# Eight-core cross-attention stack: bias rows in two buffers, requested a stage ahead, and the residual sum moved behind the first scores

## The chip, the cores and the metric

The kernel runs on the 8 cores of one Trainium2 chip. The batch has 8 members and each core computes one of them, alone: no core talks to another. Every core has a TensorE (matrix products into PSUM banks), a VectorE and a ScalarE (element by element), a GpSimd (POOL), and queues that start DMA transfers; each engine runs its own list of instructions in order, and semaphores hold them together. The metric is the device time in microseconds of the slowest core.

## The reference

Four layers of cross attention are run on x (112 x 512 for each batch member) against a context ctx (375 x 512), all in float32:

```
L0, L3:  q = x Wq + bq;  k, v = [ctx; x] Wkv + bkv          (16 heads of 32, masked)
         a = softmax(q k^T / 32) v;  a = a Wo + bo + x
         out = gelu(rmsnorm(a) W1 + b1) W2 + b2 + x
L1:      twice: x = x + attention(layernorm(x), ctx) Wo + bo  (16 heads of 128, one extra key and value)
         x = x + gelu(layernorm(x) W1 + b1) W2 + b2
L2:      x = x + attention(layernorm(x), ctx) Wo + bo;  x = x + gelu(layernorm(x) W1 + b1) W2 + b2
```

Every "+ bo + x" and "+ b2 + x" is a bias row of 512 numbers, the same for all 112 rows of x, and the residual x. There are nine of them (`ADDS`).

## The kernel before

The order of all work is one list, `PLAN`, written out by `make_plan`. Each engine walks the same list and issues its own part of every item, in that order; an item that doesn't concern an engine is skipped by it. So the position of an item in the list sets the order on each engine's queue, and nothing else does.

The five attention blocks are L0 (group 0), L1a (groups 1 to 4), L1b (groups 5 to 8), L2 (group 9) and L3 (group 10); a group is 512 columns of the weights. Four MLPs stand behind L0, L1b, L2 and L3. Products that need more than one pass split their operands into a high and a low part: ScalarE writes the high part, VectorE the difference (`lo_of`, L862), and TensorE makes three matmuls (L541 to L543). The weights come in units of 128 x 2048 through 12 slots of `raw`/`wsp`, requested by SP in the order of their use.

Between two blocks stands `boundary(i)`: `add` i (the product in bank `O_B` plus `xb`, which is x + bias row, prepared earlier), `layernorm` i (statistics on VectorE, the power -0.5 on GpSimd at L527, the scaling on VectorE at L984 or L986), `turn_h` (TensorE transposes to `hT`, L660; ScalarE and VectorE copy two quarters each), and then `resid` i + 1: the sum `xb` = x + bias row i + 1 for the next `add`, on VectorE at L960. Items in `between` come ahead of `turn_h`; items in `behind` come last. Behind boundaries 1, 2 and 4 stand the query (matmuls L583, biased on ScalarE, split chunk by chunk on VectorE at L916 and L862), and `first_scores` (matmuls L599, minimum L928 or L931, exponential L781, normalisation L939 and L943), then a value tile. Behind boundary 1 also the split of a weight unit. Behind boundary 5 stands a value tile, and behind boundary 6 the split of x, the query and two key chunks; `first_scores(10)` follows it in the list.

GpSimd walks the list too. For `resid` i it waits until sum i - 1 has been made (semaphore `residual`), since there is one buffer, and issues the DMA that spreads bias row i over 112 partitions (L523). It does so behind its power of the same boundary, which stands ahead of it in the list. For the first `norm` of each group of L1 it requests the value bias row `V<-vrow` (L534). Boundary 6 has no normalisation (kind "turn").

The MLP (`mlp`) runs four units u: `fc1` (L672, gelu on ScalarE at L824, cast and split on VectorE at L1015 and L862), the split of `w2`, and `fc2` (L541 to L543), which waits for both.

Of the kernel before, what the change touches and what calls it, by code (L numbers as in the profile page):

```python
# [23 lines left out]
ALU = mybir.AluOpType  # L24
# [3 lines left out]
B, LQ, LC, D = 8, 112, 375, 512  # L28
P = 128
# [37 lines left out]
ADDS = ["L0.bo", "L0.b2", "L1a.bo", "L1b.bo", "L1.b2", "L2.bo", "L2.b2", "L3.bo", "L3.b2"]  # L67
# [18 lines left out]
def make_plan():  # L86
# [13 lines left out]
    def put(*items):  # L100
        plan.extend(items)
# [83 lines left out]

    def boundary(i, between=(), behind=()):

        put(("add", i), ("layernorm", i), *between, ("turn_h", i), ("resid", i + 1), *behind)

    def first_scores(g):  # L190

# [15 lines left out]
    put(("values", 0, 2), ("values", 0, 3))  # L207
    wide_attention(0, [(1, c) for c in range(GC)], [both(("o", 0)), both(("v", 1))], [("values", 1, 0)], [("values", 1, 1)])
    boundary(0, [("values", 1, 2)])
    mlp(0, [("k", 2)])  # L210
    boundary(1, [("keys", 2, 0)], [*both(("v", 2)), ("query", 1), *first_scores(1), ("values", 2, 0)])

    head_attention(1, ("k", 3), (), 1, 1)
    for g in (2, 3):
        head_attention(g, ("k", g + 2))
    head_attention(4, ("k", 6), [("values", 5, 0)])
    boundary(2, [("values", 5, 1)], [("query", 5), *first_scores(5), ("values", 5, 2)])
    for g in (5, 6, 7):
        head_attention(g, ("k", g + 2))
# [139 lines left out]
def program(nc, ctx_d, xt_d, x_d, w_d, vec_d, rows_d, value_rows_d, mask_int_d, mask_bool_d, out_d):  # L359
    with ExitStack() as st:  # L360
        def sb(name, shape, dt=F32):
            return st.enter_context(nc.sbuf_tensor(name, shape, dt))

        def sem(name):
            return st.enter_context(nc.semaphore(name))
# [20 lines left out]
        value_rows = flat[:, 4 * LX + 440:4 * LX + 440 + 2 * GF].rearrange("p (a f) -> p a f", a=2)  # L386
        x = sb("x", [P, D])
        xb = sb("xb", [P, D])
        brow = sb("brow", [P, D])
        hT = sb("hT", [P, KC, LQ])  # L390
        mask_i = sb("mask_i", [P, LX])
        mask_b = sb("mask_b", [P, LC])
# [8 lines left out]


        raw_in = [[sem(f"unit_in{i}_half{h}") for h in range(2)] for i in range(SLOTS)]
        vec_in, xt_in, x_in, mask_i_in, mask_b_in, rows_in, brow_in = (
            sem(n + "_in") for n in ("vectors", "x_t", "x", "mask_int", "mask_bool", "value_rows", "bias_row"))
        vrow_in = [sem(f"value_bias_in{i}") for i in range(2)]
        out_done = sem("out_stored")
        const = sem("constants")
# [9 lines left out]
        added, residual, n_stat, normed, h_dve, g_hi, g_split, prepared, mask_clear, masks = (  # L418
            sem(n) for n in ("added", "residual_prepared", "norm_step", "normed", "turned_h_high_half", "gelu_hi", "gelu_split",
                             "prepared", "masks_cleared", "masks_prepared"))  # L420
# [6 lines left out]
        def raw_of(unit):  # L427
            return raw[:, HOME[unit][0], :]
# [52 lines left out]
        @block.sync  # L481
        def _(sp):
            for unit in UNITS:
                slot, old = HOME[unit]
                if old is not None:
                    sp.wait_ge(*slot_free(old))
                for piece, arrived in enumerate(raw_in[slot]):
                    if unit[0] == "ctx":
                        ks = slice(2 * piece, 2 * piece + 2)
                        rows = raw_of(unit)[:, 0:KC * LP].rearrange("p (k t) -> p k t", k=KC)  # L490
                        sp.dma_start(rows[:, ks, 0:LC], ctx_d[:, ks, :]).then_inc(arrived, 16)
                        continue
                    half = slice(piece * WT // 2, (piece + 1) * WT // 2)
                    sp.dma_start(raw_of(unit)[:, half], w_d[WEIGHTS.index(unit)][:, half]).then_inc(arrived, 16)
                if unit == ("k", 0):

                    sp.dma_start(mask_i[0:LQ, 0:LC].bitcast(I32), mask_int_d.broadcast_to([LQ, LC])).then_inc(mask_i_in, 16)
                    sp.dma_start(x[0:LQ, :], x_d).then_inc(x_in, 16)
                    sp.dma_start(prob[0:LQ, 7, :].bitcast(U8)[:, 0:LC], mask_bool_d.broadcast_to([LQ, LC])).then_inc(mask_b_in, 16)
                    sp.dma_start(value_rows[0:8, 0, :], value_rows_d[0]).then_inc(rows_in, 16)  # L500
                    sp.dma_start(value_rows[0:8, 1, :], value_rows_d[1]).then_inc(rows_in, 16)
            sp.wait_ge(added, len(ADDS))
            sp.dma_start(out_d, x[0:LQ, :]).then_inc(out_done, 16)
            sp.wait_ge(out_done, 16)


        @block.gpsimd
        def _(pool):
            pool.memset(raw_of(("ctx", 0))[:, 0:KC * LP].rearrange("p (k t) -> p k t", k=KC)[:, :, LC:LP], 0.0).then_inc(const, 1)
            pool.memset(zero[:], 0.0).then_inc(const, 1)  # L510
            pool.memset(ident[:], 0.0).then_inc(const, 1)
            pool.memset(minus_half[:], -0.5).then_inc(const, 1)
            pool.wait_ge(const, 4)
            pool.affine_select(out=ident[:], in_=ident[:], compare_op=ALU.not_equal, fill=1.0, base=0,
                               pattern=[[-1, P]], channel_multiplier=1).then_inc(const, 1)
            for item in PLAN:
                if item[0] == "resid":
                    i = item[1]
                    if i == 0:
                        pool.wait_ge(x_in, 16)  # L520
                    else:
                        pool.wait_ge(residual, i)
                    pool.dma_start(brow[0:LQ, :], rows_d[i:i + 1, :].broadcast_to([LQ, D])).then_inc(brow_in, 16)  # L523
                elif item[0] == "layernorm" and NORMS[item[1]][0] != "turn":
                    n = POWERED.index(item[1]) + 1
                    pool.wait_ge(variance, n)
                    pool.tensor_tensor(rstd[0:LQ, 0:1], rstd[0:LQ, 0:1], minus_half[0:LQ, :], ALU.pow).then_inc(powered, 1)  # L527
                elif item[0] == "norm" and item[2] == 0 and OF[item[1]].kind == "bias":

                    g = item[1]  # L530
                    pool.wait_ge(prepared, 2)
                    if g >= 2 and OF[g - 2].kind == "bias":
                        pool.wait_ge(pv_mm, NTH["attended", g - 2, GC - 1] + 1)
                    pool.dma_start(V[119:120, g % 2, 2, :], vrow[g - 1:g, :]).then_inc(vrow_in[g % 2], 16)  # L534
# [3 lines left out]
        def _(pe):  # L538
# [80 lines left out]
            def pv(item, g, c, t=0):  # L619
                L = OF[g]  # L620
                done = NTH["attended", g, c]
                if t == 0 and done > 0:
                    pe.wait_ge(o_split, done)
                if L.kind == "bias":
                    pe.wait_ge(*turn_done(("turn", g, c)))
                    pe.wait_ge(*values_done(g, 2))
                    pe.wait_ge(vrow_in[g % 2], 16 * ((g + 1) // 2))
                    for t, (_, m) in enumerate(L.tiles):
                        last = pe.matmul(PV_B[:, 0:LQ], V[0:m, g % 2, t, c * P:(c + 1) * P], PT[0:m, CHUNK[g, c] % 2, t * LQ:(t + 1) * LQ],  # L629
                                         start=t == 0, stop=t == 2)  # L630
                else:
                    m, final = L.tiles[t][1], t == len(L.tiles) - 1
                    pe.wait_ge(*turn_done(("turn", g, c, t)))
                    pe.wait_ge(*values_done(g, t))
                    for j in range(L.nh):
                        r = slice(j * L.dh, (j + 1) * L.dh)
                        last = pe.matmul(PV_B[r, 0:LQ], V[0:m, g % 2, t, c * P + j * L.dh:c * P + (j + 1) * L.dh],
                                         turned[0:m, t, j * LQ:(j + 1) * LQ], start=t == 0, stop=final)
                    if not final:
                        return  # L640
                last.then_inc(pv_mm, 1)
# [217 lines left out]
        def _(dve):  # L859
# [91 lines left out]
            def resid(item, i):  # L951

                if i >= len(ADDS):
                    return
                dve.wait_ge(brow_in, 16 * (i + 1))
                if i == 0:
                    dve.wait_ge(x_in, 16)
                else:
                    dve.wait_ge(added, i)
                dve.tensor_tensor(xb[0:LQ, :], x[0:LQ, :], brow[0:LQ, :], ALU.add).then_inc(residual, 1)  # L960

            def add(item, i):
                dve.wait_ge(*read_done(LAST_PRODUCT[i]))
# [168 lines left out]
```

## Time and profile before

| | us |
|---|---|
| median of 3 runs | 569.54 (569.08 to 573.68) |
| the profiled execution | 569.39 |
| its span, slowest core (7) | 567.6 |
| spans of the eight cores | 561.5 to 567.6 |
| TensorE busy | 508.1 (90%) |
| VectorE busy | 310.0 (55%) |
| ScalarE busy | 294.7 (52%) |
| GpSimd busy | 14.5 (3%) |

The span runs from the first to the last instruction on the slowest core; the device time has 1.8 us more around it. An engine's busy share is a mean over stages: TensorE's 10% of idle time lies in certain places, above all at the boundaries. A row of a timeline gives the start in us from the span's start, the busy time in us, the engine, the line, the operation with what it writes and reads, the number of instructions merged, and in brackets how long the engine sat idle before it and what ended that.

### The profile page before, as it was taken

Reading aid. Unit: us, or ns where it says so; the run is one execution under the profiler, and the core shown is the slowest. Engines: PE = TensorE matmul, PEld = TensorE weight load, DVE = VectorE, ACT = ScalarE, POOL = GpSimd, SP = SyncE. Lnnn points to the kernel's source line nnn. Section 1 sums busy time; section 2 is a strip of 40 time slices with the busy share of each in tenths; the row PEclk is TensorE's granted clock in tenths of the full one; section 3 lists DMA queues with packets and bytes.
Section 4 is the critical chain, followed back from the end, with each engine's and each line's share of the span. In section 5 each row is a group of like instructions: output and inputs, shape, how many; then the busy total and the mean of one; then the engine's idle time right before and its main releaser. Section 6 shows DMA issues by size and latency. Waiting matters only on the chain.

```text
span 567.6 us, 8825 instructions; the slowest of 8 cores (561.5 to 567.6 us)
## 1 busy us (share of the span) xinstructions
PE 508.1 (90%) x3224; PEld 431.2 (76%) x3224; DVE 310.0 (55%) x681; ACT 294.7 (52%) x634; POOL 14.5 (3%) x33
## 2 busy tenths in 40 slices
PE   3899997976989999969999999989688998988697
PEld 3667676865879999858989899888555797865596
DVE  1566924644465656744565656565357265376363
ACT  2437836451565656723565656464357365376361
POOL 0000000010000000010000000000000100000000
PEclk9889999987999999997999999999877999987899
DMA  8997049990240726490090908479920089620000
GB/s 186 286 303 245 0 101 262 303 252 6 50 174 1 210 88 199 139 245 27 1 291 6 282 16 249 173 249 298 321 79 2 18 244 296 217 75 1 18 1 17
DMA packets 24281, 84.19 MB, mean 148 GB/s; under 512 B 3088, under 2 KB 3968, under 8 KB 24240
## 3 DMA queue, kind: packets, MB, share of 16 engines
q1 hardware_dynamic: 22976, 81.17, 47.0%
q0 software_dynamic: 976, 2.08, 1.3%
q8 instruction: 28, 0.46, 0.4%
q10 hardware_dynamic: 288, 0.37, 0.3%
q14 instruction: 13, 0.11, 0.1%
HBM read 83.37 MB, written 0.23 MB: 147 GB/s over the span
## 4 chain that ended last, share of the span: by engine, by line
PE 70%; DVE 14%; DMA 8%; ACT 5%; issue 2%; SPq 1%; POOL 1%; ACTq 0%
PE bank L541 14%; PE bank L543 13%; PE bank L542 13%; PE bank L672 9%; PE bank L599 6%; DMA brow<-bias_rows 6%; DVE wsp L862 5%; PE bank L583 5%; PE bank L616 5%; PE bank L629 3%; ACT wsp L722 2%; DMA raw<-weights 2%; DVE prob L943 2%; DVE prob L931 2%; ACT prob L781 1%
## 5 line engine op out<-in xcount | busy, mean ns | idle before, releaser
L862 DVE TENSOR_TENSOR wsp<-raw,wsp 128x1024 fp32r<-128x1024 f32 x98 | 117.3, 1223 | 35.4 <-ACT wsp L722 35.1
L722 ACT ACTIVATE wsp<-raw 128x1024 fp32r<-128x1024 f32 x98 | 100.2, 1056 | 16.9 <-PE bank L543 14.3
L541 PE MATMUL bank<-ctx,wsp 128*128 128x376 f32 (+1 forms) x176 | 65.1, 370 | 1.9 <-DVE wsp L862 1.9
L599 PE MATMUL bank<-K,Q 32*112 32x488 f32 (+2 forms) x240 | 51.6, 412 | 15.9 <-DVE Q L862 12.6
L672 PEld LDWEIGHTS bank<-hT,raw 128*128 128x128 f32 x512 | 61.7, 200 | 4.6 <-issue 3.7
L672 PE MATMUL bank<-hT,raw 128*128 128x112 f32 x512 | 62.1, 283 | 3.0 <-ACT hT L723 3.0
L542 PE MATMUL bank<-ctx,wsp 128*128 128x376 f32 (+1 forms) x176 | 61.5, 349 | 0.0
L543 PE MATMUL bank<-ctx,wsp 128*128 128x376 f32 (+1 forms) x176 | 61.4, 349 | 0.0
L541 PE MATMUL bank<-wsp,ctx 128*128 128x512 f32 (+3 forms) x140 | 59.6, 426 | 0.2 <-DVE wsp L862 0.2
L583 PE MATMUL bank<-hT,raw 128*128 128x112 f32 x352 | 47.8, 301 | 11.8 <-DMA hT<-x_t 9.1
L542 PE MATMUL bank<-wsp,ctx 128*128 128x512 f32 (+3 forms) x140 | 57.4, 410 | 0.0
L543 PE MATMUL bank<-wsp,ctx 128*128 128x512 f32 (+3 forms) x140 | 57.3, 410 | 0.0
L583 PEld LDWEIGHTS bank<-hT,raw 128*128 128x128 f32 x352 | 46.3, 215 | 12.8 <-issue 12.0
L722 ACT ACTIVATE V<-bank 128x512 f32<-128x512 f32 (+3 forms) x35 | 21.0, 599 | 63.3 <-PE bank L543 63.3
L599 PEld LDWEIGHTS bank<-K,Q 32*112 32x112 f32 (+1 forms) x240 | 30.7, 193 | 27.1 <-DVE Q L862 13.2
L616 PE MATMUL bank<-ident,prob 112*128 112x112 f32 (+3 forms) x272 | 40.1, 280 | 8.7 <-DVE prob L943 8.5
L616 PEld LDWEIGHTS bank<-ident,prob 112*128 112x128 f32 (+3 forms) x272 | 32.2, 153 | 16.8 <-issue 13.1
L541 PEld LDWEIGHTS bank<-ctx,wsp 128*128 128x128 f32 x176 | 33.6, 191 | 6.3 <-issue 4.8
L781 ACT ACTIVATE prob<-prob,low 112x488 f32<-112x488 f32 (+1 forms) x48 | 31.7, 664 | 11.7 <-DVE low L931 11.5
L863 DVE SCALAR_TENSOR_TENSOR K<-bank,vec,K 128x375 fp32r<-128x375 f32 (+2 forms) x44 | 27.5, 624 | 14.4 <-ACT K L723 14.4
L543 PEld LDWEIGHTS bank<-ctx,wsp 128*128 128x128 f32 x176 | 33.9, 193 | 1.3
L542 PEld LDWEIGHTS bank<-ctx,wsp 128*128 128x128 f32 x176 | 33.9, 193 | 1.0
(87 smaller groups left out, 721.0 us busy)
## 6 DMA issues: line engine op xcount, KB each, us to landing
raw<-weights SPq DMA_DIRECT2D x152, 512.0 KB, 7.3
brow<-bias_rows POOLq DMA_DIRECT2D x9, 224.0 KB, 7.3
raw<-ctx_t SPq DMA_DIRECT2D x2, 375.0 KB, 10.3
hT<-x_t ACTq DMA_DIRECT2D x1, 224.0 KB, 8.1
x<-x_rows SPq DMA_DIRECT2D x1, 224.0 KB, 13.2
out<-x SPq DMA_DIRECT2D x1, 224.0 KB, 2.4
mask_i<-mask_int SPq DMA_DIRECT2D x1, 164.1 KB, 13.2
vec<-vectors ACTq DMA_DIRECT2D x1, 138.0 KB, 9.4
```

Source lines behind the costliest of these rows:

```text
L541: pe.matmul(out, lhs(HI), rhs(HI), start=start, stop=False)
L542: pe.matmul(out, lhs(HI), rhs(LO), start=False, stop=False)
L543: return pe.matmul(out, lhs(LO), rhs(HI), start=False, stop=stop)
L583: last = pe.matmul(half_bank((T_B, Q_B), c), w[:, k, c * P:(c + 1) * P], hT[:, k, :], start=k == H_ORDER[0], stop=k == H_ORDER[-1])
L599: last = pe.matmul(S_B[S_USERS.index(user) % 2][0:LQ, 0:L.cols], Q[r, a, c * LQ:(c + 1) * LQ], K[r, slot, b, 0:L.cols], start=(a, b) == (H ...
L616: last = pe.transpose(b[0:m, n * LQ:(n + 1) * LQ], prob[0:LQ, score_row(g, SCORE[g, c] + j), t0:t0 + m], ident[0:LQ, 0:LQ])
L629: last = pe.matmul(PV_B[:, 0:LQ], V[0:m, g % 2, t, c * P:(c + 1) * P], PT[0:m, CHUNK[g, c] % 2, t * LQ:(t + 1) * LQ], start=t == 0, stop=t ...
L672: last = pe.matmul(b[:, c * LQ:(c + 1) * LQ], w[:, k, c * P:(c + 1) * P], hT[:, k, :], start=k == H_ORDER[0], stop=k == H_ORDER[-1])
L722: return act.activation(dst, src, ACT.Copy, scale=scale)
L781: act.activation(row, src, ACT.Exp, bias=low[0:LQ, n % 8:n % 8 + 1], scale=-1.0, accum_out=den[0:LQ, n % 8:n % 8 + 1]).then_inc(s_exp, 1)
L862: return dve.tensor_tensor(dst, src, hi.bitcast(F32), ALU.subtract)
L863: return dve.scalar_tensor_tensor(dst, src, bias, hi.bitcast(F32), ALU.add, ALU.subtract)
```

## The change

There are two bias-row buffers instead of one, each with a semaphore of its own. Row 0 and row 1 are both requested at the first `resid`; from then on GpSimd requests row i + 1 at `resid` i, where it requested row i before, and it waits for the same thing (sum i - 1 made), which frees the buffer that row i + 1 goes to. In `boundary` the item `resid` moves behind `behind`: on every engine's list it now comes after the query, the first scores and the value tile (boundaries 1, 2 and 4), after the value tile (5), and after the query and two key chunks (6). At boundaries 0, 3 and 7 `behind` is empty and the order stays. VectorE's sum waits for the semaphore of its buffer and otherwise does the same.

```diff
     def boundary(i, between=(), behind=()):
-        put(("add", i), ("layernorm", i), *between, ("turn_h", i), ("resid", i + 1), *behind)
+        put(("add", i), ("layernorm", i), *between, ("turn_h", i), *behind, ("resid", i + 1))
...
-        brow = sb("brow", [P, D])
+        brow = sb("brow", [P, 2, D])
...
+        brow_in = [sem(f"bias_row_in{i}") for i in range(2)]
...
                     if i == 0:
                         pool.wait_ge(x_in, 16)
+                        pool.dma_start(brow[0:LQ, 0, :], rows_d[0:1, :].broadcast_to([LQ, D])).then_inc(brow_in[0], 16)
                     else:
                         pool.wait_ge(residual, i)
-                    pool.dma_start(brow[0:LQ, :], rows_d[i:i + 1, :].broadcast_to([LQ, D])).then_inc(brow_in, 16)
+                    if i + 1 < len(ADDS):
+                        pool.dma_start(brow[0:LQ, (i + 1) % 2, :], rows_d[i + 1:i + 2, :].broadcast_to([LQ, D])).then_inc(brow_in[(i + 1) % 2], 16)
...
-                dve.wait_ge(brow_in, 16 * (i + 1))
+                dve.wait_ge(brow_in[i % 2], 16 * (i // 2 + 1))
...
-                dve.tensor_tensor(xb[0:LQ, :], x[0:LQ, :], brow[0:LQ, :], ALU.add).then_inc(residual, 1)
+                dve.tensor_tensor(xb[0:LQ, :], x[0:LQ, :], brow[0:LQ, i % 2, :], ALU.add).then_inc(residual, 1)
```

## Rows read from the trace of the kernel before

**Rows 1.** The page, part 4, chain that ended last, by line

```profile
PE bank L541 14%; PE bank L543 13%; PE bank L542 13%; PE bank L672 9%; PE bank L599 6%; DMA brow<-bias_rows 6%; DVE wsp L862 5%; PE bank L583 5%; PE bank L616 5%; PE bank L629 3%; ACT wsp L722 2%; DMA raw<-weights 2%; DVE prob L943 2%; DVE prob L931 2%; ACT prob L781 1%
```

**Rows 2.** Tile of bias rows: sums (ns), idle ahead, landing

```profile
L960 DVE TENSOR_TENSOR xb<-x,brow x9: 681/692/693, 38.1 to 537.2; 112x512 f32<-112x512 f32 x9
...
  DMA brow<-bias_rows: 33.1, 7
...
DMA to landing us min/median/max: 3.5/7.3/9.3
```

**Rows 3.** TensorE waits, core 7 (us in total, times, longest us)

```profile
PE bank L599 <- DVE Q L862: 12.6, 3, 5.7
```

**Rows 4.** Timeline, core 7, first MLP (start, us, instruction, [idle before <-releaser])

```profile
89.16 7.37 PE L672 MATMUL bank<-hT,raw 128*128 128x112 f32 x64 [1.47 <-ACT hT L723]
...
93.00 1.09 ACT L824 ACTIVATE prob<-bank,vec 128x112 f32<-128x112 f32 x4 [3.64 <-PE bank L672]
...
95.18 0.69 DVE L960 TENSOR_TENSOR xb<-x,brow 112x512 f32<-112x512 f32 x1 [6.87 <-DMA brow<-bias_rows]
...
98.11 0.46 PE L541 MATMUL bank<-wsp,hidden 128*112 128x512 f32 x1 [1.58 <-DVE wsp L862]
```

**Rows 5.** Timeline, core 7, into layer L1a

```profile
121.42 5.42 PE L583 MATMUL bank<-hT,raw 128*128 128x112 f32 x32 [0.44 <-ACT hT L723]
...
125.01 0.60 ACT L723 ACTIVATE prob<-bank,vec 128x112 f32<-128x112 f32 x2 [1.51 <-PE bank L583]
...
129.06 0.69 DVE L960 TENSOR_TENSOR xb<-x,brow 112x512 f32<-112x512 f32 x1 [7.34 <-DMA brow<-bias_rows]
...
132.51 1.28 PE L599 MATMUL bank<-K,Q 128*112 128x376 f32 x3 [5.67 <-DVE Q L862]
...
138.70 0.68 PE L599 MATMUL bank<-K,Q 128*112 128x376 f32 x3
...
139.42 0.55 DVE L928 TENSOR_REDUCE low<-bank 112x1 f32<-112x376 f32 x1 [3.19 <-PE bank L599]
```

**Rows 6.** Timeline, core 7: the next value tile and scores, at the full clock

```profile
142.17 0.48 PE L541 MATMUL bank<-wsp,ctx 128*128 128x512 f32 x1
...
145.03 0.68 PE L599 MATMUL bank<-K,Q 128*112 128x376 f32 x3
```

**Rows 7.** Timeline, core 7, into layer L1b

```profile
255.60 1.28 PE L599 MATMUL bank<-K,Q 128*112 128x376 f32 x3 [4.53 <-DVE Q L862]
...
261.69 0.68 PE L599 MATMUL bank<-K,Q 128*112 128x376 f32 x3
```

**Rows 8.** Timeline, core 7, into layer L2

```profile
408.68 1.28 PE L599 MATMUL bank<-K,Q 32*112 32x376 f32 x6 [2.42 <-DVE Q L862]
...
416.47 0.93 PE L616 MATMUL bank<-ident,prob 112*128 112x112 f32 x8
```

**Rows 9.** Windows, core 7 (length; busy of five engines; PEclk; DMA share; GB/s)

```profile
122.00:123.00 1.00, 1.00 (x6) 1.00 (x6) 0.00 (x0) 1.00 (x2) 0.00 (x0) 0.50 0.97 299
...
254.00:262.00 8.00, 6.40 (x17) 5.12 (x18) 3.34 (x12) 0.78 (x3) 0.00 (x0) 0.57 0.29 111
```

**Rows 10.** Cores: span and mean granted clock

```profile
core 4: 566.0 us, clock 0.937
...
core 7: 567.6 us, clock 0.946
```

**Rows 11.** TensorE waits, core 4

```profile
PE bank L599 <- DVE Q L862: 11.6, 3, 6.1
```

**Rows 12.** Timeline, core 4, TensorE, into layer L1a

```profile
131.26 1.28 PE L599 MATMUL bank<-K,Q 128*112 128x376 f32 x3 [6.11 <-DVE Q L862]
...
137.24 0.68 PE L599 MATMUL bank<-K,Q 128*112 128x376 f32 x3
```

**Rows 13.** Timeline, core 4, TensorE, into layer L1b

```profile
253.45 1.28 PE L599 MATMUL bank<-K,Q 128*112 128x376 f32 x3 [3.87 <-DVE Q L862]
...
258.19 0.68 PE L599 MATMUL bank<-K,Q 128*112 128x376 f32 x3
```

More of the change, by code:

```diff
@@ L403, in program @@
         raw_in = [[sem(f"unit_in{i}_half{h}") for h in range(2)] for i in range(SLOTS)]
-        vec_in, xt_in, x_in, mask_i_in, mask_b_in, rows_in, brow_in = (
-            sem(n + "_in") for n in ("vectors", "x_t", "x", "mask_int", "mask_bool", "value_rows", "bias_row"))
+        vec_in, xt_in, x_in, mask_i_in, mask_b_in, rows_in = (
+            sem(n + "_in") for n in ("vectors", "x_t", "x", "mask_int", "mask_bool", "value_rows"))
+        brow_in = [sem(f"bias_row_in{i}") for i in range(2)]
         vrow_in = [sem(f"value_bias_in{i}") for i in range(2)]
```

## The prediction

> **What bounds the kernel now.** I read the page's chain of work first. TensorE's matmul lines fill it, VectorE is second, and one transfer stands out: the bias rows' DMA holds 6% of the span, about 34 us [rows 1]. Then I read the view of that tile: nine sums of 0.69 us, ahead of which VectorE sat idle for 33.1 us in seven waits, and a landing time of 3.5 to 9.3 us after the request [rows 2]. The reader is to see that the 0.69 us is cheap and the wait is not. Then TensorE's own waits, because only what TensorE loses reaches the end: 12.6 us of its idle time end with the split of the query on VectorE (L862), in three waits of up to 5.7 us [rows 3]. So of VectorE's 33.1 us less than half is passed on. The timelines say where.
>
> GpSimd asks for a row only behind the reciprocal deviation of the same boundary, so the row comes after normalisation, transposes and turn are done. VectorE stands at L960 and can't take what is queued behind it: the split of the first query chunk, on which the first scores wait, or in the MLP the split of the first gelu tile and of w2, on which fc2 waits.
>
> **What each boundary loses (core 7, the slowest).**
>
> *Boundary 0, into the first MLP.* fc1 for two units runs from 89.16 for 7.37 us, to 96.53. The sum starts at 95.18, behind 6.87 us of idle; fc2 starts at 98.11, behind 1.58 us [rows 4]. The gelu is done at 94.09, and the sum keeps VectorE until 95.87. With the row there its cast and the splits start up to 1.7 us sooner, and fc2 starts as fc1 ends. Term: 1.6 us.
>
> *Boundary 1, into L1a.* The query matmuls run from 121.42 to 126.84. ScalarE's first query chunks are there from 125.01 on, so the split could be ready at about 125.9. It isn't, since the row comes at 129.06; then follow the sum and two weight splits, and the scores start at 132.51, 5.67 us late [rows 5]. Sum, weight splits and query split take 132.51 - 129.06 = 3.45 us together; VectorE stood idle for 7.34 us ahead of them, and the weight splits fit in there, before ScalarE's first chunk. What is late next is the end of TensorE's own query, at 126.84. Term: 5.7 us.
>
> *Boundary 2, into L1b*: 4.53 us [rows 7]. *Boundary 4, into L2*: 2.42 us [rows 8]. These three add up to the 12.6 us of [rows 3].
>
> *The other boundaries.* Boundaries 3, 5 and 7 lead into MLPs: VectorE waits there too (the rest of its seven waits), but under fc1 and a value tile that TensorE has queued; it isn't kept waiting. Boundary 6 had its row in time. All four: nothing.
>
> Waits removed on core 7: 1.6 + 12.6 = 14.2 us.
>
> **The clock term.** TensorE's idle time is followed by work at the half level, 1.2 GHz: the granted clock averages 0.57 over 254 to 262 [rows 9], where the scores of L1b had waited 4.53 us. From the first scores to the next ones, three score matmuls and twelve value matmuls, TensorE takes 138.70 - 132.51 = 6.19 us at L1a and 261.69 - 255.60 = 6.09 us at L1b [rows 5, 7]. At 2.4 GHz the twelve value matmuls take 145.03 - 142.17 = 2.86 us [rows 6], and the three score matmuls, busy 0.68 us with their overlap, about 0.5: 3.4 us. So 2.8 and 2.7 us come back if the clock stays up. At L2 the stretch from 408.68 to the first turn at 416.47 is 7.8 us [rows 8], partly a softmax chain on VectorE and ScalarE that no TensorE clock shortens; I take 1.0 us of it. Sum 6.5 us, if no idle time is left in front. The lower bound is nothing: at 122 to 123 the clock was 0.50 too [rows 9], in the query, when TensorE had had only the short idles around the transposes, the last of 0.44 us [rows 5]; so a fall needs no long wait.
>
> [...]
>
> **What is added and moved.** One more row is requested at the start, on GpSimd, which then has nothing else due; later each request stands at the same kind of place, one row further on. What stands in front of it on GpSimd is the value-row DMA of the coming group; each request waits for a sum one boundary back, long done. From request to use there is now a whole stage, the shortest about 30 us (the first two sums behind the start lie 129.06 - 95.18 = 34 us apart [rows 4, 5]), against a landing of at most 9.3 us [rows 2]. The number of transfers stays nine.
>
> Four sums, 0.69 us each, move behind the first scores. At L1a VectorE idles 3.19 us just there, waiting for the next scores [rows 5], and the value tile in front of those scores stands at L1b and L2 too; that hides the sum. Without this cover each would cost 0.69. Into L3 the list puts it between a key split and the minimum of the first scores. Bounds: nothing (VectorE has idle time there, or TensorE has other work queued) to 0.69 us; TensorE has a key chunk between its first and second scores, so I stay nearer to nothing and take 0.2. Splits and sums keep their durations.
>
> A faster TensorE asks for weights sooner. The DMA engines are nearly full at 122 to 123 (share 0.97), but at 0.29 over 254 to 262 [rows 9], and none of the waits above is for weights. I cost that at nothing; if it is wrong, the first MLP pays.
>
> **The sum.** Core 7: 567.6 - 14.2 - 6.5 + 0.2 = 547.1 us. But the time is that of the slowest of eight cores, and core 4 gains less: 566.0 us [rows 10], with waits of 11.6 us [rows 11] and none in the first MLP. Its clock term is 5.98 - 3.4 = 2.6, 4.74 - 3.4 = 1.3 and about 0.5 at L2, half of core 7's: 4.4 us [rows 12, 13]. 566.0 - 11.6 - 4.4 + 0.2 = 550.2 us. The profiled execution took 569.39 us for a span of 567.6, 1.8 more, and lies 0.15 below the median shown, so the same offset holds: 552.0 us, 3.1% less.
>
> **Rivals.**
>
> *The clock doesn't come back.* The stalls go, but the short idles around the transposes let the clock fall near the first scores anyway. For it: the half clock at 122 to 123. Against it: what falls in 254 to 262 does so behind a wait of 4.53 us that is gone. Core 4 is then at 566.0 - 11.6 + 0.2 = 554.6, the run at 556.4 us. Chance 0.20.
>
> *More half clock goes than I count.* Later stretches at half clock (in L2 and L3) shift and shrink with the new phase, and the slowest core is at core 7's 547.1 or lower: 545 to 549. For it: mean clocks of 0.937 and 0.946 [rows 10] leave 2 x 0.063 x 566.0 = 71 and 2 x 0.054 x 567.6 = 61 us at half clock, of which my terms count 9 and 13. Against it: nothing in the change touches their idle gaps. Chance 0.08.
>
> *VectorE becomes the bound after the boundary.* The moved sum delays the minimum ahead of the next exponentials at each of four places, and a slice of the removed wait turns up there: 4 x 0.69 = 2.8 us on top of the clock rival, 559 us. Against it: the idle time of 3.19 us. Chance 0.04.
>
> *The rows are still late,* because GpSimd's request stands behind one of its waits for TensorE. All waits stay and the sums cost up to 2.8 us: 570 to 572. Against it: no such wait stands between the request and its use a boundary later. Chance 0.02.
>
> *Slower, by the clock.* Removing idle time could leave TensorE in a pattern of short gaps that holds 1.2 GHz longer in the attention of L2 and L3. Half clock costs half its length, so the waits' gain of 14.2 us is eaten from 28 us more of it on, 40% more than core 4's 71: about 574 us at 38 us more. Chance 0.02.
>
> **How the numbers follow.** Forecast 0.64, the rivals 0.20, 0.08, 0.04, 0.02 and 0.02. Predicted: 552.0 us. The low end, 547, takes in core 7's 547.1 + 1.8 = 548.9 and half of the second rival; the high end, 558, is past the 556.4 of the first. About 0.15 is left out. A measurement of this kernel can tell about 1% (5.7 us) from no change: faster than 563.8 us 0.95, within it 0.03, slower 0.02.
>
> **What would show it.** Right: VectorE no longer waits for the bias rows; TensorE's wait for the query split drops from 12.6 us to under 1; fc2 of the first MLP starts without a gap; from first to second scores L1a and L1b take 3.4 us; the bias rows leave the chain; mean clocks rise to about 0.96. Wrong: a wait of the first scores for something else, such as the key split or weights; PEclk at 0.5 at the first scores; a gap ahead of the first turn of L3.

## The result: 551.3 us, 3.3% less than before

The changed kernel takes 551.27 us (median of five runs) against 569.08 (five runs on the same chip), a ratio of 0.9673 with an interval of 0.9638 to 0.9709. Predicted were 552.0 us, 547 to 558. The profiled execution took 549.31 us; its slowest core is core 5.

The page of the changed kernel, part 4: the chain that ended last, by engine and by line. It answers to [rows 1].

```profile
PE 60%; issue 26%; DVE 5%; ACT 5%; DMA 2%; SPq 1%; POOL 0%; POOLq 0%
PE bank L544 12%; PE bank L546 12%; PE bank L545 11%; PE bank L675 9%; PE bank L586 5%; PE bank L602 4%; PE bank L619 3%; PE bank L632 3%; DVE wsp L865 2%; DMA raw<-weights 2%; ACT prob L784 1%; ACT wsp L725 1%; ACT L721 1%; PE bank L640 1%; DVE prob L934 1%
```

The bias rows' DMA, 6% of the chain before, is gone from it, and no line takes its place: the work in the chain is mostly TensorE's matmuls, with a little of the weight splits (L865, L725). The 26% of "issue" (2% before) are nearly all two steps, of 53.6 and 81.7 us, in which the chain follows GpSimd back over time in which the profile shows nothing that it waited for. TensorE was busy meanwhile, so there the chain says nothing of what bounds the kernel. Core 5, the tile of the bias rows, which answers to [rows 2], and TensorE's two waits that matter here, of which the second answers to [rows 3]:

```profile
L963 DVE TENSOR_TENSOR xb<-x,brow x9: 680/683/686, 35.5 to 515.4; 112x512 f32<-112x512 f32 x9
...
  DMA x<-x_rows: 17.4, 1
...
DMA to landing us min/median/max: 3.6/7.6/10.5
```

```profile
PE bank L619 <- DVE prob L946: 8.5, 8, 2.3
...
PE bank L602 <- DVE Q L865: 0.2, 1, 0.2
```

The sum still takes 0.68 us and a row still lands 3.6 to 10.5 us after its request, median 7.6. The transfer is no faster; it's only early now. The idle time that remains ahead of a sum is the first one's, for x. What the query split costs TensorE fell from 12.6 us to 0.2. TensorE's largest wait behind the start is now that of the first turns in the wide attention, for the normalised probabilities (L946): 8.5 us on core 5 and on core 7, where it was 8.5 before too.

### Core 7, milestone by milestone

Core 7, timeline of the changed kernel, TensorE: fc1 and fc2 of the first MLP, then query, first scores and next scores of L1a and of L1b, then query, first scores and first turn of L2. They answer to [rows 4, 5, 7, 8].

```profile
86.80 8.97 PE L675 MATMUL bank<-hT,raw 128*128 128x112 f32 x64 [1.49 <-ACT hT L726]
95.68 0.45 PE L544 MATMUL bank<-wsp,hidden 128*112 128x512 f32 x1
```

```profile
118.99 3.79 PE L586 MATMUL bank<-hT,raw 128*128 128x112 f32 x32 [0.44 <-ACT hT L726]
123.02 0.77 PE L602 MATMUL bank<-K,Q 128*112 128x376 f32 x3 [0.23 <-DVE Q L865]
...
126.40 0.68 PE L602 MATMUL bank<-K,Q 128*112 128x376 f32 x3
```

```profile
234.96 3.79 PE L586 MATMUL bank<-hT,raw 128*128 128x112 f32 x32 [0.44 <-ACT hT L726]
238.52 0.74 PE L602 MATMUL bank<-K,Q 128*112 128x376 f32 x3
...
241.90 0.68 PE L602 MATMUL bank<-K,Q 128*112 128x376 f32 x3
```

```profile
382.71 5.42 PE L586 MATMUL bank<-hT,raw 128*128 128x112 f32 x32 [1.02 <-ACT hT L726]
388.07 0.77 PE L602 MATMUL bank<-K,Q 32*112 32x376 f32 x6
...
395.04 0.93 PE L619 MATMUL bank<-ident,prob 112*128 112x112 f32 x8
```

And two rows of the kernel before, core 7, the queries of L1b and L2, needed beside them:

```profile
247.27 3.80 PE L583 MATMUL bank<-hT,raw 128*128 128x112 f32 x32 [0.43 <-ACT hT L723]
```

```profile
402.47 3.79 PE L583 MATMUL bank<-hT,raw 128*128 128x112 f32 x32 [1.03 <-ACT hT L723]
```

| core 7 | before | after | lead | gained here | predicted |
|---|---|---|---|---|---|
| fc1, first MLP | 89.16 | 86.80 | 2.36 | 2.36 | 0 |
| fc2, first MLP | 98.11 | 95.68 | 2.43 | 0.07 | 1.6 |
| query, L1a | 121.42 | 118.99 | 2.43 | 0 | 0 |
| second scores, L1a | 138.70 | 126.40 | 12.30 | 9.87 | 5.7 + 2.8 = 8.5 |
| query, L1b | 247.27 | 234.96 | 12.31 | 0.01 | 0 |
| second scores, L1b | 261.69 | 241.90 | 19.79 | 7.48 | 4.5 + 2.7 = 7.2 |
| query, L2 | 402.47 | 382.71 | 19.76 | -0.03 | 0 |
| first turn, L2 | 416.47 | 395.04 | 21.43 | 1.67 | 2.4 + 1.0 = 3.4 |
| end | 567.6 | 546.4 | 21.2 | -0.2 | -0.2 |

Behind the first MLP nothing is gained between the places that the prediction named, and all at them; 2.36 us are gained ahead of it, at no such place. From first to second scores core 7 takes 3.38 us at L1a and at L1b (6.19 and 6.09 before). It is so on all eight cores: 4.7 to 6.2 us at either place before, 3.4 now. Four rows differ from the forecast by more than a microsecond, the first of them ahead of the first boundary and the others by TensorE's clock:

- *fc1 and fc2.* Before, fc1 took 7.37 us and fc2 came 1.58 us after its end. Now fc2 starts as fc1 ends, as predicted; but fc1 takes 8.97 us, since it runs partly at half clock. The wait is gone and the time isn't.
- *L1a.* The query took 5.42 us before, partly at half clock, and takes 3.79 now: 1.6 us that no term counted.
- *L2.* The reverse: the query took 3.79 us before and takes 5.42 now. That hands back 1.6 of the 2.4 us of the wait removed. The stretch from first scores to first turn went from 7.79 to 6.97 us: 0.8, where 1.0 was predicted.

The 2.36 us ahead of fc1 lie before the first boundary: the input landed 0.2 us sooner, and the two stretches at half clock of before, at 19 to 22 and 33 to 35, aren't there. So core 7's total is near the forecast partly by luck: 2.4 us that nobody forecast, and 1.4 too much at L1a, stand against 1.5 us missing in the first MLP and 1.7 at L2.

### Core 4 and the clock

Cores: span and mean granted clock of the changed kernel, which answers to [rows 10].

```profile
core 4: 543.8 us, clock 0.969
core 5: 547.5 us, clock 0.956
...
core 7: 546.4 us, clock 0.963
```

The prediction had core 4 last, at 550.2 us. It is the first, at 543.8. Its windows from 28 to 36 us, before and after, and its fc1 of the first MLP, before and after (window columns as in [rows 9]):

```profile
28.00:36.00 8.00, 6.89 (x24) 5.23 (x25) 6.31 (x22) 4.18 (x10) 0.00 (x0) 0.79 0.99 284
```

```profile
28.00:36.00 8.00, 6.86 (x34) 4.80 (x31) 5.87 (x11) 4.56 (x9) 0.00 (x0) 1.00 1.02 290
```

```profile
89.13 9.00 PE L672 MATMUL bank<-hT,raw 128*128 128x112 f32 x64 [1.47 <-ACT hT L723]
```

```profile
90.66 7.37 PE L675 MATMUL bank<-hT,raw 128*128 128x112 f32 x64 [1.48 <-ACT hT L726]
```

Core 4's fc1 went from 9.00 to 7.37 us, core 7's from 7.37 to 8.97, each behind the same wait of 1.5 us. The place of this stretch isn't a property of the kernel. Counted in windows of one microsecond, core 4 had 75 with a granted clock under 0.8 before and 35 after; 11 of the 40 that went lie at L1a and L1b, where the prediction put them. At L2 its query took 5.42 us before and 3.80 after, the opposite of core 7's; and behind L2's first turn, at 413.76 before and 395.39 after, where 420 to 436 had been at half clock, core 4 gained another 22.2 - 18.4 = 3.8 us. Half clock from 400 to 411 is left there.

Core 4's milestones: the first wait for a weight split, before and after; the second scores of L1a and of L1b after ([rows 12, 13] have them before); L2's first turn, before and after.

```profile
17.18 0.46 PE L541 MATMUL bank<-ctx,wsp 128*128 128x488 f32 x1 [1.82 <-DVE wsp L862]
```

```profile
19.71 0.74 PE L544 MATMUL bank<-ctx,wsp 128*128 128x488 f32 x1 [3.77 <-DVE wsp L865]
...
128.66 0.68 PE L602 MATMUL bank<-K,Q 128*112 128x376 f32 x3
...
244.17 0.68 PE L602 MATMUL bank<-K,Q 128*112 128x376 f32 x3
```

```profile
413.76 0.93 PE L616 MATMUL bank<-ident,prob 112*128 112x112 f32 x8
```

```profile
395.39 0.96 PE L619 MATMUL bank<-ident,prob 112*128 112x112 f32 x8 [1.07 <-DVE prob L946]
```

Its lead over before is 8.6 us at L1a's second scores, 14.0 at L1b's, 18.4 at L2's first turn and 22.2 at the end. So it gained 8.6 us up to L1a's second scores, where 8.7 were forecast; 5.4 for 5.2 to L1b's; 4.4 for 2.1 to L2's first turn; and 3.8 for nothing behind it. It came 1.5 us later to fc1 than before, behind the longer wait for the first weight split, and the fc1 at full clock made up for that. The late first split isn't the change's: in the runs below it is there in kernels of either kind.

### The profile page after: what moved, and what is told of

The parts are those of the page before. It is cut to its first block, busy times and chain, and to the rows that moved or that the text cites. A ratio compares the mean times of both kernels' runs of the same rounds, so it can differ in the third digit from the quotient of the medians.

```text
span 547.5 us, 8826 instructions; the slowest of 8 cores (543.8 to 547.5 us)
## 1 busy us (share of the span) xinstructions
PE 502.3 (92%) x3224; PEld 427.6 (78%) x3224; DVE 309.8 (57%) x681; ACT 294.4 (54%) x634; POOL 14.5 (3%) x33
## 4 chain that ended last, share of the span: by engine, by line
PE 60%; issue 26%; DVE 5%; ACT 5%; DMA 2%; SPq 1%; POOL 0%; POOLq 0%
PE bank L544 12%; PE bank L546 12%; PE bank L545 11%; PE bank L675 9%; PE bank L586 5%; PE bank L602 4%; PE bank L619 3%; PE bank L632 3%; DVE wsp L865 2%; DMA raw<-weights 2%; ACT prob L784 1%; ACT wsp L725 1%; ACT L721 1%; PE bank L640 1%; DVE prob L934 1%
## 5 line engine op out<-in xcount | busy, mean ns | idle before, releaser
L865 DVE TENSOR_TENSOR wsp<-raw,wsp 128x1024 fp32r<-128x1024 f32 x98 | 117.3, 1223 | 36.1 <-ACT wsp L725 35.9
L725 ACT ACTIVATE wsp<-raw 128x1024 fp32r<-128x1024 f32 x98 | 100.2, 1056 | 15.1 <-PE bank L546 12.7
L544 PE MATMUL bank<-wsp,ctx 128*128 128x512 f32 (+3 forms) x140 | 57.6, 412 | 0.2 <-DVE wsp L865 0.2
L546 PE MATMUL bank<-wsp,ctx 128*128 128x512 f32 (+3 forms) x140 | 55.7, 398 | 0.0
L545 PE MATMUL bank<-wsp,ctx 128*128 128x512 f32 (+3 forms) x140 | 55.6, 397 | 0.0
L602 PE MATMUL bank<-K,Q 32*112 32x488 f32 (+2 forms) x240 | 49.6, 397 | 3.3 <-DVE low L934 2.5
L725 ACT ACTIVATE V<-bank 128x512 f32<-128x512 f32 (+3 forms) x35 | 21.0, 599 | 58.8 <-PE bank L546 58.8
L602 PEld LDWEIGHTS bank<-K,Q 32*112 32x112 f32 (+1 forms) x240 | 29.2, 183 | 13.9 <-issue 6.2
L544 PEld LDWEIGHTS bank<-ctx,wsp 128*128 128x128 f32 x176 | 33.7, 192 | 6.9 <-issue 5.1
L827 ACT ACTIVATE prob<-bank,vec 128x112 f32<-128x112 f32 x64 | 17.5, 361 | 33.1 <-PE bank L675 33.1
L546 PEld LDWEIGHTS bank<-ctx,wsp 128*128 128x128 f32 x176 | 34.0, 193 | 1.2
## 6 DMA issues: line engine op xcount, KB each, us to landing
mask_i<-mask_int SPq DMA_DIRECT2D x1, 164.1 KB, 12.3
```

The costliest lines, as they stand in the source:

```text
L544: pe.matmul(out, lhs(HI), rhs(HI), start=start, stop=False)
L545: pe.matmul(out, lhs(HI), rhs(LO), start=False, stop=False)
L546: return pe.matmul(out, lhs(LO), rhs(HI), start=False, stop=stop)
L602: last = pe.matmul(S_B[S_USERS.index(user) % 2][0:LQ, 0:L.cols], Q[r, a, c * LQ:(c + 1) * LQ], K[r, slot, b, 0:L.cols], start=(a, b) == (H ...
L725: return act.activation(dst, src, ACT.Copy, scale=scale)
L827: last = act.activation(gelu[:, u % 2, c * LQ:(c + 1) * LQ], b[:, c * LQ:(c + 1) * LQ], function, bias=vec[:, at:at + 1])
```

## The experiments

Theory: TensorE loses the waits for the query split (and for the gelu split) because the row comes late, and pays a second time in clock after each; the sum's own place and duration don't matter. Rivals: the place is what brings the gain; the waits alone are the price, and the clock changed by chance; VectorE becomes the bound next.

### One part alone: two buffers, the sum where it was

```diff
- put(("add", i), ("layernorm", i), *between, ("turn_h", i), *behind, ("resid", i + 1))
+ put(("add", i), ("layernorm", i), *between, ("turn_h", i), ("resid", i + 1), *behind)
```

> The changed kernel with the sum back ahead of the queries and first scores: only the two buffers and the early requests stay. Theory (what cost time is the lateness of the row; the place of the sum matters only while it is late): VectorE never waits for a row, the sum's 0.69 us lies in its idle time between the transposed copies and the first query chunk, and the time is that of the changed kernel, 551 us, ratio to before 0.966 to 0.971. Rival (the move does the work at L1a, L1b and L2, since VectorE is then free for the query split): most of the 12.6 us of query waits return, 560 us or more, ratio 0.985 to 0.99.

Measured: 550.74 us, ratio 0.967 (0.9633 to 0.9707), the same as with both parts. Its timeline, core 4, into L1a:

```profile
121.66 0.68 DVE L963 TENSOR_TENSOR xb<-x,brow 112x512 f32<-112x512 f32 x1
...
125.47 0.78 PE L602 MATMUL bank<-K,Q 128*112 128x376 f32 x3 [0.23 <-DVE Q L865]
```

The sum stands ahead of the first scores again and falls into VectorE's idle time ahead of ScalarE's first query chunk. The scores wait 0.23 us, as in the changed kernel. Once the row is early, the place of the sum is worth nothing that the intervals, some 2 us to either side, can tell.

### The other part alone: one buffer, the sum behind the first scores

```diff
  (the kernel before, with the changed kernel's order)
- put(("add", i), ("layernorm", i), *between, ("turn_h", i), ("resid", i + 1), *behind)
+ put(("add", i), ("layernorm", i), *between, ("turn_h", i), *behind, ("resid", i + 1))
```

> The kernel before with one buffer and the late request, but the sum behind the first scores and the value tile. Theory (lateness): at L1a, L1b and L2 the row lands while VectorE does the query split and the first softmax, so nearly all of the three query waits goes here too; what is left is the first MLP (1 to 3 us ahead of fc2, where the list doesn't change) and up to 1 us at each of the three places where the sum is reached just before its row, ahead of the minimum of the next scores: 553 to 556 us, ratio 0.972 to 0.978. So either part alone would bring most of it. Rival (the early request is what counts): the wait only goes with the sum and stops the softmax of the second scores for several us, 560 us or more.

Measured: 550.87 us, ratio 0.9677 (0.9641 to 0.9713). That was missed: what was expected to be left of the late rows doesn't show in the total. The tile of the bias rows, core 5, and its sums in the first MLP and at L1a; then TensorE's wait for the first weight split on core 5, and its wait ahead of fc2 of the first MLP on core 0:

```profile
  DMA brow<-bias_rows: 13.6, 4
```

```profile
95.18 0.69 DVE L960 TENSOR_TENSOR xb<-x,brow 112x512 f32<-112x512 f32 x1 [5.08 <-DMA brow<-bias_rows]
```

```profile
128.69 0.68 DVE L960 TENSOR_TENSOR xb<-x,brow 112x512 f32<-112x512 f32 x1
```

```profile
20.00 0.75 PE L541 MATMUL bank<-ctx,wsp 128*128 128x488 f32 x1 [3.90 <-DVE wsp L862]
```

```profile
98.01 0.45 PE L541 MATMUL bank<-wsp,hidden 128*112 128x512 f32 x1 [2.07 <-DVE wsp L862]
```

VectorE still sits idle for 13.6 us of late rows, all of it on the way into MLPs, where the list has no scores to put the sum behind. At L1a the row has landed when the sum's turn comes, at 128.69: the move gives the row the time of the first scores. What is left in the first MLP is TensorE's wait ahead of fc2: 2.07 us on core 0, 1.06 on core 6 and none on the other six. The slowest core, 5, has none; its longest wait for a split, 3.90 us, is that for the first one, at 20.00 us, and has nothing to do with the rows. So the remainder isn't told from nothing here. The two parts aren't additive: either brings the whole gain, as far as the intervals can tell.

### The clock alone: extra matmuls in the old waits

```diff
  (the kernel before; in scores, ahead of the wait for the query split)
+ FILL = {(1, 0, 0): 14, (5, 0, 0): 16, (9, 0, 0): 9}      # L1a, L1b, L2
+ if (g, c, part) in FILL:
+     bank_free(s_free, S_USERS, user, 2)
+     for _ in range(FILL[g, c, part]):
+         pe.matmul(S_B[S_USERS.index(user) % 2][:, 0:LP], ctx[:, HI, 0, 0:P], ctx[:, HI, 1, 0:LP], start=True, stop=True)
  pe.wait_ge(q_split, GC * NTH["query", g] + c + 1)
```

> The kernel before, with all its waits for the rows, and TensorE kept at work in three of them: ahead of the first scores of L1a, L1b and L2 it runs 14, 16 and 9 extra matmuls of 376 columns (2.4, 2.7 and 1.5 us at the full clock) into the bank that the scores then overwrite. Theory (a clock term of 4.4 to 6.5 us stands beside the 12.6 us of idle time, and comes from the idle time): the clock stays up in most of the three stretches, first to second scores of L1b take 3.4 us instead of 6.1, and the time falls by 3 to 6 us although more work is done: 563 to 566 us, ratio 0.989 to 0.995. Rival (the clock would be low there anyway, or the gain of the change was the waits alone): no gain or up to 2 us more, ratio 1.000 to 1.004.

Measured: 566.77 us, ratio 0.9946 (0.992 to 0.9971). The scores still wait for the query split; the kernel does 39 matmuls more and is 3 us faster. Core 4, TensorE's timeline at L1b (the fill, the first and the second scores) and at L2 (first scores, first turn):

```profile
246.58 3.00 PE L597 MATMUL bank<-ctx 128*128 128x376 f32 x16
250.59 0.77 PE L607 MATMUL bank<-K,Q 128*112 128x376 f32 x3 [1.00 <-DVE Q L870]
...
253.99 0.68 PE L607 MATMUL bank<-K,Q 128*112 128x376 f32 x3
```

```profile
402.33 0.77 PE L607 MATMUL bank<-K,Q 32*112 32x376 f32 x6 [1.43 <-DVE Q L870]
...
410.60 0.93 PE L624 MATMUL bank<-ident,prob 112*128 112x112 f32 x8
```

At L1b the stretch takes 253.99 - 250.59 = 3.40 us, as in the changed kernel, with the row still late (VectorE waits 6.08 us for it there, and 6.18 before). All eight cores take 3.35 to 3.41 us at L1b, with at most 1.53 us of wait left. So the clock's part is real and apart from the wait's. At L2 the filled stretch takes 8.27 us, more than before (core 4: 413.76 - 406.76 = 7.00 us; core 7: 7.79, [rows 8]), and at L1a core 4 gets back only part of it (4.95 us from 129.49 to 134.44, [rows 12] 5.98). There the five cores that still waited 1.91 to 3.42 us took 4.79 to 4.95, and the three that waited 1.27 or less took 3.28 to 3.38. So this filling doesn't always hold the clock, and 3 us is about half of the 4.4 to 6.5 us that the prediction gave to it.

### The waits back again, by work on VectorE

```diff
  (the changed kernel; VectorE, ahead of the first query split of L1a, L1b and L2)
+ if chunks == [0] and g in (1, 5, 9):
+     for _ in range(DELAY):                                # 6, then 10
+         dve.tensor_tensor(xb[0:LQ, :], x[0:LQ, :], x[0:LQ, :], ALU.add).then_inc(delayed, 1)
+         delays[0] += 1
+         dve.wait_ge(delayed, delays[0])
```

> The changed kernel with six extra sums of 112 x 512 on VectorE (0.69 us each and a short gap, 4.3 us in all, into xb, overwritten by the real sum) ahead of the first query split of L1a, L1b and L2: it puts the stall back without any late row. Theory: TensorE waits for the split 4 us at L1a, about 3.5 at L1b and 2 to 3 at L2, 10 us in all, and the clock falls behind the waits as it did before, for 3 to 6 us more: 564 to 567 us, ratio 0.990 to 0.997. Rival (waits alone, no clock term): the loss is TensorE's waits and no more, 561 us, ratio 0.985. Rival (other places gained, not these): less than 5 us lost.

> The changed kernel with ten extra sums on VectorE (7.2 us) ahead of the first query split of L1a, L1b and L2, where the run with six had waits of 4.6, 1.35 and 0.8 us and half clock behind the first alone. Waits worked out from those: 7.5, 4.2 and 3.7 us, 15.4 in all. Theory (the clock falls behind a wait of some 4 us and not behind one of 1.4): now it falls at all three places, 2 to 2.8 us each at L1a and L1b and about 1 at L2, so 20 to 22 us lost against the changed kernel: 571 to 573 us, ratio 1.003 to 1.008. Rival (waits alone): 15.4 us lost, 566.5 us, ratio 0.994.

With six sums: 558.94 us, ratio 0.9825 (0.9783 to 0.9868). The 564 to 567 us expected were missed; it came out lower because VectorE's idle time ahead of the query took more of the six sums than I had worked out: TensorE waited 6.7 us in three waits. Core 0, first and second scores of L1a and of L1b:

```profile
128.57 1.28 PE L606 MATMUL bank<-K,Q 128*112 128x376 f32 x3 [4.58 <-DVE Q L869]
...
134.01 0.68 PE L606 MATMUL bank<-K,Q 128*112 128x376 f32 x3
```

```profile
247.70 0.79 PE L606 MATMUL bank<-K,Q 128*112 128x376 f32 x3 [1.35 <-DVE Q L869]
...
251.11 0.68 PE L606 MATMUL bank<-K,Q 128*112 128x376 f32 x3
```

The wait of 4.58 us is followed by the half clock (the first scores 1.28 us instead of 0.78, and 5.44 us to the second ones); that of 1.35 isn't (3.41 us). The loss against the changed kernel (551.27 us, and 550.52 when it ran once more) is 8 us: 6.7 of waits, and a rest of 1 to 1.5 us, which fits the clock at L1a but isn't clear of the rival of waits alone by itself (561 us expected for that). Seven cores waited 6.7 us; core 5 waited 3.6, its 1.5 at L1a among them, and took 3.39 us to the second scores.

With ten sums: 572.66 us, ratio 1.0065 (1.0039 to 1.0091). Core 0, TensorE's waits, and first and second scores of L1b:

```profile
PE bank L606 <- DVE Q L869: 15.4, 3, 7.5
```

```profile
253.31 1.28 PE L606 MATMUL bank<-K,Q 128*112 128x376 f32 x3 [4.26 <-DVE Q L869]
...
259.28 0.68 PE L606 MATMUL bank<-K,Q 128*112 128x376 f32 x3
```

Four sums more cost 13.7 us, and 15.4 - 6.7 = 8.7 of them are waits. On core 0 all three places now run at half clock behind the wait: 5.72 us at L1a, 5.97 at L1b (3.38 in the changed kernel) and 8.68 at L2 (6.97). The whole loss against the changed kernel is 21 to 22 us for 15.4 us of waits (12.3 to 13.9 on three of the cores); waits alone would have ended at some 566.5. That is the change's gain run backwards, with the rows early: it's the late split of the query, whatever makes it late, and the clock's share is about 6 us.

### Is the sum in anyone's way where it is now?

```diff
  (the changed kernel; resid, ahead of the sum)
+ if i > 0:
+     for _ in range(2):
+         dve.tensor_tensor(xb[0:LQ, :], x[0:LQ, :], brow[0:LQ, i % 2, :], ALU.add).then_inc(delayed, 1)
+         delays[0] += 1
+         dve.wait_ge(delayed, delays[0])
```

> The changed kernel with every sum but the first made three times in its place (1.4 us more of VectorE each). Theory (the moved sum is hidden at L1a, L1b and L2 and costs a part of itself into L3 alone): 0 to 1.5 us more than the changed kernel, 551 to 552.5 us, ratio 0.967 to 0.970. Rival (VectorE's work behind the first scores is on the path at each of four places): 5.8 us more, 557 us, ratio 0.977.

Measured: 551.75 us, ratio 0.9707 (0.9669 to 0.9744). Eight boundaries with 1.4 us more work each on VectorE cost 0.5 to 1.2 us in all, within what the intervals leave open. The second scores of L3, core 1:

```profile
475.60 1.41 PE L603 MATMUL bank<-K,Q 32*112 32x488 f32 x6 [0.55 <-DVE low L935]
```

They wait 0.52 to 0.55 us on all eight cores. In the changed kernel these scores (474.16 on core 5) wait for nothing. L3 is where the prediction put the only cost of the move, and L1a and L1b hide even three sums (3.4 us from first to second scores on every core). VectorE isn't the bound there.

### The waits that are left: extra matmuls ahead of the first turns

```diff
  (the changed kernel; in turn, wide attention of L0, L2 and L3)
+ if t == 0 and c > 0:
+     for _ in range(FILL):                                 # 8, then 4
+         pe.matmul(b[:, 0:LP], ctx[:, HI, 0, 0:P], ctx[:, HI, 1, 0:LP], start=True, stop=True)
  pe.wait_ge(s_prob, SCORE[g, c] + L.nh)
```

> The changed kernel with 8 extra matmuls of 376 columns (1.4 us at the full clock) on TensorE ahead of each of the nine first turns of chunks 1 to 3 in L0, L2 and L3, where it waits up to 2.2 us for the normalised probabilities; they go to the bank that the turn then overwrites. It is the profile's next place: PEclk is 0.5 for 10 us in L2 and 10 us in L3. If the clock there is low because of these waits, it stays up and 3 to 8 us go: 543 to 548 us, ratio 0.954 to 0.963. If the softmax chain on VectorE and ScalarE sets the pace there, TensorE's clock gives nothing, and the fill costs 0 to 3 us: ratio 0.967 to 0.973.

> The changed kernel once more, on the chip and beside the runs of the two that follow: 551 us, ratio 0.965 to 0.970. It is what the other two are held against.

> The kernel with 8 extra matmuls ahead of nine turns, now in five rounds. Theory (the clock in L2 and L3 stays up and a part of TensorE's work there is on the path, so the fill gains 2 to 4 us): 547 to 549 us, ratio 0.959 to 0.965. Rival (the 548.7 us measured were chance): 551 us, as the changed kernel.

> The same with 4 extra matmuls (0.7 us) in each place, of waits of up to 2.2 us. If a shorter remaining gap is enough for the clock, it stays up in L2 and L3 as with 8 and the time is 547 to 549 us. If 1.5 us of remaining idle time, several times in a row, lets it fall as before, the time is that of the changed kernel, 551 us.

| kernel | us | ratio to before | mean clock, eight cores |
|---|---|---|---|
| changed kernel, once more | 550.52 | 0.9678 (0.9655 to 0.9701) | 0.950 to 0.971 |
| 8 matmuls, first time | 548.68 | 0.9642 (0.9593 to 0.9691) | 0.975 to 0.994 |
| 8 matmuls, again | 548.57 | 0.9638 (0.9614 to 0.9661) | 0.972 to 0.991 |
| 4 matmuls | 547.61 | 0.9623 (0.9597 to 0.9649) | 0.969 to 0.984 |

TensorE's wait for the normalised probabilities in the changed kernel (core 5), with eight extra matmuls (core 5) and with four (core 6); over all eight cores they are 8.5 to 9.6, 2.2 to 3.3 and 4.8 to 5.9 us:

```profile
PE bank L619 <- DVE prob L946: 8.5, 8, 2.3
```

```profile
PE bank L625 <- DVE prob L952: 2.2, 5, 0.7
```

```profile
PE bank L625 <- DVE prob L952: 4.8, 8, 1.4
```

The waits are filled and not removed: eight matmuls leave 2.2 of 8.5 us, four leave 4.8. The clock rises with either. Four give 2.9 us over the changed kernel on the same chip, and their intervals just clear each other (0.9649 against 0.9655); eight give 1.9, with intervals that overlap slightly. The version with four is the fastest of all that ran, 3.8% under the kernel before, and it does more work than the changed kernel. Whether four is better than eight isn't settled.

## Why the prediction was right, and where not

- *What bounds, and that the rows' wait is only half passed on:* right. VectorE's 33.1 us of idle time went, TensorE's 12.6 fell to 0.2, the rows left the chain.
- *The waits, 12.6 us at L1a, L1b and L2:* right on both cores that were worked out. Ten sums that bring 15.4 us of waits back cost at least these. The 11.6 us taken for core 4 leave out 0.68 us ahead of fc2 of the second MLP (at 375.83, behind a sum that began only at 372.89, when its row came), which is gone in the changed kernel; the prediction put that boundary at nothing.
- *The first MLP, 1.6 us:* missed on core 7. The gap closed as predicted, but the half clock fell into fc1, and 0.07 us were gained.
- *The clock at L1a and L1b, 2.8 and 2.7 us:* right, on all eight cores. 3.38 us for what was predicted at 3.4; filling the old wait at L1b brings it back alone (3.40), and a new wait takes it away (5.97).
- *The clock at L2, 1.0 us:* the stretch gave 0.8, but the query ahead of it is outside of the term and took 1.6 back on core 7, while core 4 gained 1.6 there.
- *The move, 0.2 us:* right in size, wrong in weight. The prediction costs the move as a price to pay for the sum. It's as good a remedy as the two buffers by itself, as the run with one buffer shows; that each part alone would do was not seen.
- *Transfers cost nothing:* right; core 7 loses nothing between the milestones from 126 to 383 us.
- *Core 4 is the slowest, at 550.2:* this is the step that failed. Core 4 gained 22.2 us and not 15.8, and ended first; core 5 ended last. The term that was mis-sized is its clock term: 4.4 us, for 22.2 - 11.6 = 10.6 beside the waits it counted. Its parts at L1a and L1b held; what was missed is L2, with 0.5 us for some 2.7, and everything behind L2's first turn, with nothing for 3.8.

That the total came out within 0.7 us is in part luck. The forecast was core 4's sum, which was 6.4 us off; core 7's 547.1 measured 546.4, with errors of up to 2.4 us that cancel; and the slowest of eight lay 1.1 us over that. Nothing in the prediction says that these should meet at 552. What it got right on its merits is the size of the waits and of the clock behind them at L1a and L1b, 18 of core 7's 21 us.

Half clock that isn't tied to the rows' waits is what moved between the cores. In the traces fc1 took 9.00 and 7.37 us on core 4, and 7.37 and 8.97 on core 7, behind the same 1.5 us. The Trainium skill, page "TensorE: Matmul & The Clock Gate", section "Part 1: The HAM clock gate", says that the window of the clock's activity monitor runs freely, and that one kernel therefore has a different number of slow matmuls at its start from run to run. These rows agree in kind, inside the kernel and between cores; no run here shows the monitor's part in it. A mean clock of 0.937 in one execution isn't core 4's own, and a forecast by core from it isn't worth a separate sum.

Of the rivals, *the clock doesn't come back* (556.4 us) fell: it does at both places on all eight cores. *More half clock goes* came true in kind, though its 545 to 549 us did not: in windows of one microsecond, the ends included, the eight cores had 60 to 76 with a granted clock under 0.8 before and 37 to 49 after, 12 to 39 fewer on each core, where the terms counted 9 and 13 us. How much of that the change caused at other places than L1a and L1b, and how much is chance between two executions, stays open. *VectorE becomes the bound* and *the rows are still late* show nowhere, and *slower by the clock* didn't happen.

## What to carry to other kernels

When a cheap instruction waits in an in-order queue for a small transfer, count what stands behind it: here a 0.69 us sum held up the first scores of three layers and cost 12.6 us of waits and some 6 us of clock. Ask for the transfer a stage earlier, or move the instruction behind the urgent work; either is enough, and the simpler one will do. Work out a gain on the milestones of one core, from the places where the waits stand, and leave differences of clock among cores to the range.

## What was not expected of the hardware

- Extra work on TensorE made the kernel faster twice: 39 matmuls in the old waits gave 3 us, and short fills ahead of the first turns 1.9 and 2.9 us, these with the mean clock up from about 0.96 to 0.98.
- The price of a wait isn't its length: 4.58 us at L1a was followed by 2 us of lost clock on core 0, 1.35 us at L1b by none. But 2.00 us on core 4, behind 14 fill matmuls, was followed by 1.6 us of it (4.95 against 3.38), and fc1 behind 1.5 us ran at full clock on one core and half on another. The length of a wait alone doesn't tell what follows it, though ahead of the first scores of L1a and L1b, in the changed runs with fills and delays, 1.53 us and less cost no clock and 1.91 us and more did.
